# The right half of x loaded in 32x32 blocks and turned by VectorE from batch 3 on

**Trace summary.** How to read it: one execution, slowest core, us unless ns; L and a number is a source line. 1 busy time by engine, 2 the same in 40 slices (tenths; PEclk the granted TensorE clock), 3 DMA queues, 4 the chain that set the end, 5 groups by cost and what they waited for, 6 DMA issues and landing times.

```text
span 404.0 us, 7261 instructions
## 1 busy us (share of the span) xinstructions
PE 394.2 (98%) x2578; PEld 360.4 (89%) x2578; DVE 349.5 (87%) x344; ACT 256.1 (63%) x321; POOL 51.1 (13%) x78
## 2 busy tenths in 40 slices
PE   7898999999999999999999999999999999999996
PEld 7898999887899999999999999999999999999885
DVE  0599899979999899989998999988999899988830
ACT  2799876746666676676675577756665785654621
POOL 1112010111111012201010200010010200110100
PEclk9999999999999999999999999999999999999999
DMA  8999867997999999998489947999489984744511
GB/s 224 373 310 315 303 145 181 208 221 228 248 207 284 233 227 243 285 245 244 154 290 256 246 124 215 284 237 233 158 254 261 225 221 151 215 132 138 150 52 52
DMA packets 64630, 88.57 MB, mean 219 GB/s; under 512 B 7250, under 2 KB 48210, under 8 KB 64594
## 3 DMA queue, kind: packets, MB, share of 16 engines
q1 hardware_dynamic: 58752, 79.71, 77.0%
q10 hardware_dynamic: 5842, 8.40, 6.3%
HBM read 79.70 MB, written 8.39 MB: 218 GB/s over the span
## 4 chain that ended last, share of the span: by engine, by line
PE 77%; DVE 11%; ACT 4%; DMA 4%; issue 1%; SPq 1%; POOL 0%; DVEq 0%; POOLq 0%; ACTq 0%
PE second_ps L400 38%; PE first_ps L369 36%; PE turn_ps L352 3%; DVE natural L671 2%; DMA natural<-in_L_cond_weight_dram 2%; ACT masks L473 2%; DVE w_lo_left L675 2%; DMA masks<-in_mask_Bx4096x_ik_dram 2%; DVE masks L656 2%; ACT WT L468 1%; DVE M_lo L664 1%; DVE h_lo L664 1%; DVE x_lo L680 1%; DVE h_lo L687 1%; DVE w_lo_right L664 1%
## 5 line engine op out<-in xcount | busy, mean ns | idle before, releaser
L369 PE MATMUL first_ps<-x_lo,M_hi 128*128 128x256 f32 x416 | 118.4, 285 | 0.6 <-DVE M_lo L664 0.6
L369 PE MATMUL first_ps<-x_hi,M_lo 128*128 128x256 f32 x416 | 117.7, 283 | 0.0
L369 PE MATMUL first_ps<-x_hi,M_hi 128*128 128x256 f32 x416 | 117.7, 283 | 0.0
L488 ACT CAST M_hi<-masks 128x1024 fp32r<-128x1024 f32 (+1 forms) x57 | 57.6, 1011 | 79.9 <-PE first_ps L369 39.6
L656 DVE SCALAR_TENSOR_TENSOR masks<-masks,coeffs,WT 128x1024 f32<-128x1024 f32 x60 | 78.3, 1311 | 13.8 <-ACT WT L468 13.8
L369 PEld LDWEIGHTS first_ps<-x_lo,M_hi 128*128 128x128 f32 x416 | 79.7, 192 | 1.9 <-DVE M_lo L664 0.8
L671 DVE STREAM_TRANSPOSE natural<-natural 128x1024 f32<-128x1024 f32 x64 | 78.9, 1235 | 2.9 <-POOL natural L302 2.9
L302 POOL TENSOR_TENSOR natural<-natural,ident 32x128 f32<-32x128 f32 x64 | 43.7, 683 | 297.4 <-DMA natural<-in_L_cond_weight_dram 297.4
L369 PEld LDWEIGHTS first_ps<-x_hi,M_hi 128*128 128x128 f32 x416 | 79.7, 192 | 0.9
L369 PEld LDWEIGHTS first_ps<-x_hi,M_lo 128*128 128x128 f32 x416 | 79.7, 192 | 0.0
L664 DVE TENSOR_TENSOR M_lo<-masks,M_hi 128x1024 fp32r<-128x1024 f32 (+1 forms) x57 | 66.5, 1167 | 12.7 <-ACT M_hi L488 12.4
(11 more groups left out here) (77 smaller groups left out, 544.3 us busy)
## 6 DMA issues: line engine op xcount, KB each, us to landing
natural<-in_L_cond_weight_dram SPq DMA_DIRECT2D x256, 128.0 KB, 5.0
masks<-in_mask_Bx4096x_ik_dram SPq DMA_DIRECT2D x60, 512.0 KB, 8.2
out_dram<-out_sb ACTq DMA_DIRECT2D x32, 256.0 KB, 4.4
x_nat<-in_x_dram SPq DMA_DIRECT2D x14, 512.0 KB, 7.2
W_nat<-in_L_cond_W_dram SPq DMA_DIRECT2D x8, 512.0 KB, 7.9
natural<-in_mask_Bx4096x_ik_dram SPq DMA_DIRECT2D x4, 512.0 KB, 8.0
natural<-in_x_dram SPq DMA_DIRECT2D x2, 512.0 KB, 9.5
bias_col<-in_L_cond_b_dram ACTq DMA_DIRECT2D x4, 1.0 KB, 6.9
```

The lines of the kernel that those rows point to most:

```text
L369: done = nc.tensor.matmul(acc(b, u), left, right, start=(k == 0 and u % 2 == 0 and j == 0), stop=(k == K - 1 and u % 2 == 1 and j == 2))
L488: done = nc.scalar.copy(part.rearrange("p u (a j) -> p a u j", j=SQ), whole[:, :, u0:u0 + part.shape[1], :])
```

**Old kernel.**

- median of 3 runs: 403.95 us (403.78 to 405.43)
- profiled execution: 405.76 us, its span 404.0 us
- TensorE busy: 394.2 us, 98%, granted clock 1.0 of full speed
- VectorE busy: 349.5 us, 87%
- ScalarE busy: 256.1 us, 63%
- GpSimd busy: 51.1 us, 13%
- HBM read, written: 79.70 MB, 8.39 MB

**Reference program.**

```
h = x + (x @ W.T + bias) + (x @ (2*mask - 1)) * coeff      # mask: 1024 x 1024 int32 for each batch
out = h + h @ weight[ids].T                                # ids picks one of 8 weights of 1024 x 1024
```

**Patch.**

`x_nat` is laid out as two halves, [128, 2, 2, 512]. Of batches 0 to 2 nothing else changes, nor of the left half of any batch. From batch 3 on (`BLOCK_X`) the right half is loaded by `load_x_blocks`, in slots 3 to 6 of the batch before, one chunk of 128 columns in each slot, as four DMAs of 32 KB behind the slot's weight unit. Each DMA takes 32 columns of all 256 rows and puts its 32 x 32 blocks side by side into 32 partitions, so that each contiguous run is 32 floats. `turn_x(b, 1)` is no longer issued for these batches. VectorE turns all blocks in place by one transpose of 128 x 1024 (`turn_x_blocks`) at the end of slot 1 of the batch itself; ScalarE rounds (`round_x`) and VectorE forms the rest (`rest_x`) in slot 2, from SBUF and not from PSUM. The counts of the semaphore `x_turned` are adapted, and TensorE's wait ahead of the left half's turning is now for the left half of the batch before.

```diff
-        x_nat = sb("x_nat", [P, ST, D], F32)
+        x_nat = sb("x_nat", [P, 2, ST, HALF], F32)
...
+        x_blocks = x_nat[:, 1, :, :].rearrange("p s c -> p (s c)")
...
+        def turned_count(b, half):
+            return half_count(b, half) if b < BLOCK_X else 2 * BLOCK_X + b - BLOCK_X
...
+            def load_x_blocks(b, k):
+
+                if b == BLOCK_X:
+                    sp.wait_ge(x_turned, turned_count(b - 1, 1) + 1)
+                else:
+                    sp.wait_ge(x_done, half_count(b - 1, 1) + 1)
+                for q in range(GRP):
+                    at = HALF + k * P + q * SQ
+                    sp.dma_start(x_blocks[q * SQ:(q + 1) * SQ, k * S:(k + 1) * S].rearrange("r (g j) -> r g j", j=SQ),
+                                 x[b, :, at:at + SQ].rearrange("(g r) j -> r g j", r=SQ)).then_inc(x_loaded[1], DMA)
...
                 if n - 2 < CHUNKS:
                     load_unit(n - 2)
+                if 3 <= i < 7 and b + 1 < B:
+                    load_x_blocks(b + 1, i - 3)
                 if i == 2 and b + 1 < B:
-                    for half in range(2):
-                        load_x(b + 1, half)
+                    load_x(b + 1, 0)
...
                 n = half_count(b, half)
-                if b < 2:
+                if b > BLOCK_X:
+                    pe.wait_ge(x_done, half_count(b - 1, 0) + 1)
+                elif b < 2:
...
                 if i == 4 and b + 1 < B:
                     turn_x(b + 1, 0)
-                if i == 7 and b + 1 < B:
-                    turn_x(b + 1, 1)
...
             def round_x(b, half):
-                act.wait_ge(x_turned, half_count(b, half) + 1)
-                nc.scalar.copy(x_half(x_hi, h_hi, b, half), turned_x).then_inc(x_hi_done, 1)
+                source = turned_x
+                if b >= BLOCK_X and half:
+                    act.wait_ge(first_done, K * b)
+                    act.wait_ge(x_blocks_turned, b - BLOCK_X + 1)
+                    source = x_blocks.rearrange("p (k s) -> p k s", s=S)
+                else:
+                    act.wait_ge(x_turned, turned_count(b, half) + 1)
+                nc.scalar.copy(x_half(x_hi, h_hi, b, half), source).then_inc(x_hi_done, 1)
...
                 round_w(n - 5)
+                if b >= BLOCK_X and i == 2:
+                    round_x(b, 1)
...
                     round_h(b)
-                    if b + 1 < B:
-                        round_x(b + 1, 1)
...
+            def turn_x_blocks(b):
+                dve.wait_ge(x_loaded[1], DMA * (2 + K // 2 * GRP * (b - BLOCK_X + 1)))
+                nc.vector.transpose(x_blocks, x_blocks).then_inc(x_blocks_turned, 1)
...
                 rest_w(g)
+                if b >= BLOCK_X and i == 1:
+                    turn_x_blocks(b)
+                if b >= BLOCK_X and i == 2:
+                    rest_x(b, 1)
...
                     rest_h(b)
-                    if b + 1 < B:
-                        rest_x(b + 1, 1)
```

**Effect.** The edit saved 1.2% of the run time.

| | before | after |
|---|---|---|
| median | 403.95 us (5 runs, 403.76 to 406.09) | 400.16 us (399.34 to 400.50) |
| ratio to before, 95% interval | | 0.988 (0.9849 to 0.9911) |
| profiled execution, its span | 405.76 us, 404.0 us | 400.16 us, 398.4 us |
| TensorE busy | 394.2 us | 389.9 us |
| VectorE busy | 349.5 us | 356.3 us |

A forecast was written before the change was run, and what follows sets the result against it. TensorE, busy 98%, was taken to bound the kernel. Removing 5 x 0.89 = 4.45 us, with nothing added, took the median from 403.95 to 399.5 us, stated as 399.6; range 398.8 to 403.6 us.

The forecast's parts named there:

- The bound and what is removed: TensorE bounds the kernel; one turning of eight transposes leaves each of batches 3 to 7, 0.89 us each, 4.45 us in all.
- VectorE's sum: VectorE's batch grows from 43.7 to 44.9 us by a 1.2 us transpose; with waiting, some 45.3 of 45.77 us.
- The step that held the prediction up: VectorE's need per batch, some 45.3 us, fits in TensorE's 45.77 us with half a microsecond to spare.
- The three places: Points where VectorE must deliver in time: chunk 1's rest of M, next batch's rest of h, chunk 3's rest of M; no cost.
- the first: Rest of M for chunk 1, behind the rest of h: 0.9 us to spare before TensorE needs it.
- the other two: Rest of h ready at 239.7 for a product beginning at 240.0; slot 2's rest of M for chunk 3, 1.5 us to spare.
- ScalarE and SyncE: ScalarE's moved rounding costs nothing; SyncE's block issues, about 1.9 us in slots 3 to 6, delay a mask load 0.7 us, within prefetch.
- The packets: Right half's load as 128-byte packets: 14 ns each, net 2.3 us a batch of DMA time, hidden; costlier-packet rival over 33 ns, 0.17.
- my 33 ns: Time per small packet at which the DMA engines become the bound, from free room read against a share of 1.10.
- VectorE takes over: Rival: VectorE's batch reaches 46.2 us, 0.45 us over; five batches lose 2.2 us, giving 401 to 402 us; chance 0.14, partly.

**Why the prediction was right, point by point.**

- **The bound and what is removed.** Right. 4.45 us were forecast, 4.49 us came in the main stretch; the turning put back took exactly that. The profiled 400.16 us lies 1.1 us under my 401.3 because of the opening; the median, also 400.16 us, lies 0.6 us above my 399.6.
- **VectorE's sum.** 44.9 us busy a batch forecast; the windows give 44.11 / 45 x 45.75 = 44.8 and 44.36 / 45 x 45.75 = 45.1. The remaining waits were 0.9 us in the rows shown, where I took 0.4 us; the doubled transpose puts the whole need at some 45.5 and not 45.3 us. The step that held the prediction up was right, its margin about half as large as I wrote.
- **The three places.** At the first, the rest of M was done at 237.97 + 1.18 = 239.15 us and wanted at 237.10 + 2.88 = 239.98: 0.8 us of room, 0.9 forecast. No wait of TensorE for VectorE stands in the main stretch at the other two either.
- **ScalarE and SyncE.** No cost showed. ScalarE's order, rounding of x ahead of the signs, cost nothing only because VectorE's subtraction filled the time; the kernel without it lost 0.68 us a batch there. I had not seen that.
- **The packets.** 14 ns taken, 15 ns the mean in the trace, and hidden; a second load of 4096 packets a batch was hidden too. The stretch from 107 to 152 us, with a share of 1.07 after the change, showed no cost either. The measure of the room was weaker than I wrote: a share of 1.10 from 287 to 332 us, in the kernel without the transpose, cost nothing, so my 33 ns are no shown threshold. The Trainium skill's caution on transfers under 512 bytes (DMA: Bandwidth & Descriptors, section Specifications) is about line rate, and here the rate of 0.5 MB a batch didn't matter. For the read-modify-write that it names, the 15 ns leave little room, but no run separates it.
- **VectorE takes over.** Not in the change. It does in the kernels with two and three transposes and in both with both halves in blocks, and with the right half's rest on GpSimd. My argument for the rival used the wrong stretch: the 42.99 of 45 us from 107 to 152 us are almost all batch 2, and the first transpose of the blocks begins at 153.23 us. After the change VectorE is busy 42.39 us there, and its fullest stretches are the later ones, with 44.36 us.

**What to carry to other kernels.**

Work moved off the full engine pays one for one until the next engine is full, and the room of the next one can be measured by doubling the added instruction: here one more of 1.2 us took the whole gain back. Small runs in a DMA were cheap here, where few bytes go that way; count the packets and read the time of one in the trace, because the share of a queue moved by 8.8 points between kernels with the same packets. Before work is given to an idle engine, look at what both engines read at that moment and at what stands ahead of it in the idle engine's queue.

**What the runs showed of the hardware that I had not expected.**

- A GpSimd instruction with two SBUF operands of 128 x 1024 f32 (2.4 to 3.2 us) lengthens a VectorE instruction with two SBUF operands that begins after it: from 1.28 to 2.67 and 2.91 us, from 1.22 to 2.25 us and to 3.31 us. Each of the four ends 1.1 us behind GpSimd's end. One that began first keeps its 1.27 us. A transpose with one operand beside it stays at 1.23 us, and eight instructions with one operand in PSUM stay at 3.22 us together.
- A packet took 15.1 to 15.6 ns on average with 128 bytes and 13.8 ns with 64. Twice the packets at half the run changed neither the main stretch (292.78 us) nor, against as many packets of 128 bytes, the share (80.3% and 80.9%).
- TensorE's granted clock fell to 0.5 (1.2 GHz) for about 3 us behind a wait of 1.82 us in one trace and of 4.07 us in another; behind a wait of 1.68 us it stayed at 1.0. Each fall lengthened the piece behind it by 1.5 us (4.63 against 3.14, 7.50 against 6.02).
